# Gate one tile ahead of up in two gated MLPs

**Profiler page.** One profiled execution on the slowest core, in us unless ns is written; L12 is line 12 of the kernel. 1 busy time (PEld: TensorE's weight loads), 2 busy tenths in 40 slices (PEclk: granted clock), 3 DMA queues, 4 the chain that ended last, 5 costly groups with the idle time before them and its releaser, 6 DMA issues.

```text
span 93.3 us, 1691 instructions; the slowest of 8 cores (91.5 to 93.3 us)
## 1 busy us (share of the span) xinstructions
PE 81.3 (87%) x551; PEld 63.8 (68%) x551; DVE 71.2 (76%) x176; ACT 59.7 (64%) x125; POOL 34.2 (37%) x57
## 2 busy tenths in 40 slices
PE   5987998938899989599999999959979989999960
PEld 1334885724432778299999789949859865699950
DVE  5889758964968658798999899996854879539860
ACT  5407656099999787939999598883036283359500
POOL 6590596406386649103006553430405303000000
PEclk9999999999999999999999999999999999999999
DMA  1999899999993999601501506700000000000002
GB/s 33 155 145 185 273 314 349 253 243 287 343 376 117 195 259 232 109 7 47 121 0 40 129 0 167 175 5 0 0 0 0 0 7 0 0 4 7 0 20 93
DMA packets 6681, 10.93 MB, mean 117 GB/s; under 512 B 784, under 2 KB 4112, under 8 KB 6672
## 3 DMA queue, kind: packets, MB, share of 16 engines
q1 hardware_dynamic: 5120, 7.15, 27.4%
q0 software_dynamic: 1552, 3.67, 18.2%
HBM read 6.88 MB, written 0.26 MB: 77 GB/s over the span
## 4 chain that ended last, share of the span: by engine, by line
PE 50%; DMA 20%; ACT 11%; DVE 9%; SPq 3%; issue 3%; POOL 2%
PE bank L973 36%; DMA wfc_raw<-in_wfc 15%; PE bank L1029 4%; DMA down_raw<-grid 4%; PE bank L1160 3%; SPq L396 3%; PE bank L1142 3%; ACT probs L623 2%; DVE down_raw L743 2%; PE bank L1051 2%; ACT qst L618 1%; ACT wqk L629 1%; ACT in_full L572 1%; ACT wproj_hi L541 1%; POOL down_8bit L461 1%
## 5 line engine op out<-in xcount | busy, mean ns | idle before, releaser
L1029 PE MATMUL bank<-zeros_b 128*128 128x512 bf16 x33 | 10.4, 456 | 1.0 <-DVE zeros_b L749 1.0
L872 DVE TENSOR_REDUCE m<-bank 128x2 f32<-128x512 f32 (+1 forms) x12 | 7.6, 684 | 3.3 <-PE bank L1116 3.2
L478 POOL TENSOR_TENSOR rstd<-mv,neg_half 128x1 f32<-128x1 f32 x8 | 4.7, 582 | 10.3 <-DVE mv L780 10.1
L1142 PE MATMUL bank<-qst,kst 128*128 128x512 f32 x12 | 5.0, 469 | 2.4 <-ACT qst L618 1.9
L919 DVE SCALAR_TENSOR_TENSOR wfc_raw<-bank,columns,wproj_raw 128x256 f32<-128x256 f32 x12 | 5.6, 480 | 1.9 <-PE bank L973 1.6
L676 ACT ACTIVATE wproj_raw<-bank,columns 128x256 f32<-128x256 f32 x12 | 5.6, 471 | 1.8 <-PE bank L973 1.7
L623 ACT ACTIVATE probs<-bank 128x512 f32<-128x512 f32 x12 | 6.6, 598 | 0.3 <-PE bank L1142 0.2
L1029 PEld LDWEIGHTS bank<-zeros_b 128*128 128x128 bf16 x33 | 3.5, 114 | 4.7 <-issue 2.2
L973 PE MATMUL bank<-down_8bit,mid_hi 128*128 128x256 f32 x24 | 5.7, 289 | 1.0 <-POOL down_8bit L461 1.0
L519 POOL TENSOR_SCALAR_AFFINE_SELECT probs<-probs 128x512 f32<-128x512 f32 x6 | 4.3, 744 | 5.8 <-ACT probs L623 5.8
L684 ACT ACTIVATE mid_hi<-wfc_raw 128x256 fp32r<-128x256 f32 x12 | 5.0, 413 | 1.7 <-DVE wfc_raw L919 1.7
(11 more groups left out here) (236 smaller groups left out, 268.1 us busy)
## 6 DMA issues: line engine op xcount, KB each, us to landing
wfc_raw<-in_wfc SPq DMA_DIRECT2D x1, 1024.0 KB, 14.4
wproj_raw<-in_wproj SPq DMA_DIRECT2D x1, 1024.0 KB, 18.3
wfc_lo<-wfc_raw POOLq DMA_DIRECT2D x2, 512.0 KB, 5.9
gate_raw<-in_gate_w SPq DMA_DIRECT2D x1, 768.0 KB, 11.2
up_raw<-in_up_w SPq DMA_DIRECT2D x1, 768.0 KB, 16.1
down_raw<-in_down_w SPq DMA_DIRECT2D x1, 768.0 KB, 10.9
gate_raw<-grid POOLq DMA_DIRECT2D x2, 384.0 KB, 6.3
up_raw<-grid_up POOLq DMA_DIRECT2D x2, 384.0 KB, 3.4
```

Of the source, the lines that this page charges most:

```text
L478: pool.tensor_tensor(rstd[:, i, c:c + 1], v, neg_half[:, :], ALU.pow).then_inc(rstd_ok[i], 1)
L872: dve.reduce_max(dst, src, axis=AX_X).then_inc(max_ok[i], 1)
L1029: pe.matmul(bank(step, i)[:, :], zeros_b[:, :], zeros_b[:, :].unsqueeze(1).broadcast_to([P, 4, P]), start=True, stop=True)
L1142: ins = pe.matmul(b[:, :], keys, qst[:, 4 * g:4 * g + 4, tokens(min(i, 1))], start=True, stop=not masked)
```

**Old kernel.**

| what | us |
|---|---|
| time, median of 3 runs | 95.25 (95.21 to 95.31) |
| the profiled execution's own time | 94.98 |
| its span, slowest core (core 2) | 93.3 |
| spans of the eight cores | 91.5 to 93.3 |
| TensorE busy | 81.3 (87%) |
| VectorE busy | 71.2 (76%) |
| ScalarE busy | 59.7 (64%) |
| GpSimd busy | 34.2 (37%) |

**Computes.**

```python
x = x + attn_a(layernorm(x))      # attention with 16 heads, then an MLP with gelu
x = x + ffn(layernorm(x))         # first gated MLP  (steps gu, down)
x = x + attn_b(layernorm(x))      # attention with one head
x = x + ffn(layernorm(x))         # second gated MLP (steps gv, dv), same weights

def ffn(x):                       # x: 256 tokens x 256 features
    gate = silu((x @ fp8(gate_w)) * gate_scale)       # 256 x 768
    up   =       (x @ fp8(up_w))  * up_scale          # 256 x 768
    return ((gate * up) @ fp8(down_w)) * down_scale   # 256 x 256
```

**Change tried.** The fills are made in the order gate 0, gate 1, up 0, gate 2, up 1, gate 3, up 2, gate 4, up 3, gate 5, up 4, up 5. The first two of them now interleave their high and low products. The fill of a number keeps its bank (`FFN_BANKS` is not edited), so that the banks are filled in the order 0, 2, 1, 7, 5, 0, 3, 2, 1, 7, 5, 3. The counts that the other engines wait for follow the new order. The order of work on ScalarE and VectorE is as it was.

```diff
--- before.py
+++ after.py
@@ -73,6 +73,7 @@
 SELECTED = (0, 1)
 
 
+FFN_ORDER = (0, 2, 1, 4, 3, 6, 5, 8, 7, 10, 9, 11)
 FFN_BANKS = (0, 1, 2, 5, 7, 3) * 2
 BANK = {("tr1", 0): 0, ("tr1", 1): (1, 5), ("k", 0): 2, ("q", 0): (3, 4), ("selk", 0): 0, ("selq", 0): (5, 6, 7, 4),
         ("vp", 0): 2, ("sm", 0): (0, 1, 2, 3), ("sm", 1): (5, 6, 7, 4), ("sm", 2): (5, 6, 7, 4), ("mt", 0): (0, 1),
@@ -255,11 +256,17 @@
 
             return parts is None or parts[-1] == parts_of(step, i) - 1
 
+        def fill_order(step, i, parts):
+
+            if step in ("gu", "gv"):
+                return FFN_ORDER
+            return parts or range(parts_of(step, i))
+
         def counts(keys):
 
             at, reached = {}, [0, 0]
             for (step, i), parts in keys:
-                for r in parts or range(parts_of(step, i)):
+                for r in fill_order(step, i, parts):
                     at[(step, i, r)] = reached[half_of(step, i, r)]
                     reached[half_of(step, i, r)] += 1
             return at
@@ -357,7 +364,7 @@
             return {"wo": cur_ok[1], "out": cur_ok[4]}[step][i], 1
 
 
-        FILLS = [(s, i, r) for (s, i), parts in ITEMS if (s, i) in BANK for r in parts or range(parts_of(s, i))]
+        FILLS = [(s, i, r) for (s, i), parts in ITEMS if (s, i) in BANK for r in fill_order(s, i, parts)]
         before, held = {}, {}
         for s, i, r in FILLS:
             b = BANK[(s, i)][r] if isinstance(BANK[(s, i)], tuple) else BANK[(s, i)]
@@ -1274,16 +1281,14 @@
                         return [tuple([(bank(step, i, 2 * t + j)[:, 0:S], w8[n][:, k, P * t:P * t + P], part[:, k, :])
                                        for k in range(KT)] for part in (in_hi, in_lo))]
 
-                    for t in range(MT_FF):
-                        for j in range(2):
-                            emptied(step, i, 2 * t + j)
-                            if t > 0:
-                                both(ffn_tile(t, j), src, key)
-                        if t == 0:
-                            for j in range(2):
-                                high_products(ffn_tile(t, j), src)
-                            for j in range(2):
-                                low_products(ffn_tile(t, j), src, key)
+                    for r in FFN_ORDER[:2]:
+                        emptied(step, i, r)
+                        high_products(ffn_tile(r // 2, r % 2), src)
+                    for r in FFN_ORDER[:2]:
+                        low_products(ffn_tile(r // 2, r % 2), src, key)
+                    for r in FFN_ORDER[2:]:
+                        emptied(step, i, r)
+                        both(ffn_tile(r // 2, r % 2), src, key)
                 if step in ("down", "dv"):
 
                     n = FFN[{"down": "gu", "dv": "gv"}[step]]
```

**Predicted.** The prediction took the per-tile chain on three engines, ending in down, which TensorE makes in order, as what counts; 0.25 us (first MLP) plus 0.2 us (second) turn 95.25 into about 95.7 us, range 95.3 to 96.1.

**After the run.** The edit cost 1.7% of the run time.

The changed kernel takes 96.75 us (median of 4 runs, 96.15 to 96.97) beside 95.28 us before (95.21 to 96.07): a ratio of 1.0166, 95% interval 1.0128 to 1.0204, slower by about 1.5 us. The profiled execution took 96.84 us, with a span of 95.0 us on its slowest core, core 7.

The account below looks back on a forecast made before the run.

Parts of the forecast that it names:

- The wait and the 0.7 us delay: First MLP: the second pair of matmuls waits for ScalarE's read of bank 2, three pairs behind it, 0.7 us later.
- The delay alone is hidden: First MLP: TensorE had waited 0.98 us for down's weights, so the 0.7 us delay by itself costs nothing.
- Last rounded copy 0.2 to 0.3 us past its turn in the first MLP: End of the first MLP: products crowd, so the last rounded copy comes 0.2 to 0.3 us past its turn in down.
- the predicted 0.25: First MLP's term in the sum, 0.25 us, for the last rounded copy coming late for down.
- Second MLP 0.2 us longer: Second MLP: product 5 starts near 87.35 instead of 87.13, behind tile 3's remainder; down waits about 0.2 us longer.
- VectorE not held, time 95.1 us, as the way to the other side: Both MLPs: remainder does not hold VectorE, weights' wait hides the delay, product 5 starts at 87.02; 95.1 us; faster 0.08.
- The forecast of a slower kernel: Whole kernel: 95.25 becomes about 95.7 us; chance of slower 0.75, same 0.17, faster 0.08.
- two small terms: 0.25 us in the first MLP and 0.2 us in the second, both from down waiting for the last rounded copy.

**Why the prediction was right about the sign and wrong about the size.**

The main cause of the measured 1.5 us is a wait that the new order makes at the start of the first MLP: gate 1, now second in line, needs a bank that ScalarE reads only behind a table load. TensorE idles for 1.0 us on every core, and on five of the eight cores in the profiled execution its granted clock then fell to half for about 3 us; over four executions 16 of 32 core executions had a low mean clock, under 0.985. With banks exchanged between gate and up, so that gate 1 is made in a bank already free, which keeps the new order and takes the wait away, the kernel took 95.50 us beside 95.13 before (ratio 1.0027, interval 0.9992 to 1.0061). With the old order and a wait for that bank, 1.64 to 1.68 us long, it took 96.73 us (ratio 1.0191), as much as the changed kernel.

Below, a fill is the group of four matmuls that makes the gate or the up of one tile of 128 inner features in a PSUM bank. A product is VectorE's gate times up of a tile; the rounded copy (ScalarE) and the remainder (VectorE) are its high and low part, which TensorE takes in down.

- **The wait and the 0.7 us delay: right.** The prediction put TensorE 0.7 us behind at down; where the clock held, down's first matmul came 7.03 us after the first gate instead of 6.31.
- **"The delay alone is hidden" by the 0.98 us wait for down's weights: this step failed.** It took for granted that TensorE resumes at its old pace, and the sum had no term for the clock. Where the clock held, 0.69 to 0.72 us of that wait was still left, so there TensorE's own delay did fit. But on five of the eight profiled cores the pairs of matmuls took 0.43 us instead of 0.23 in windows with a granted clock of 0.50, and down began 8.53 to 8.56 us after the first gate. That is 2.2 us late, more than the 0.98 us (1.42 on half of the cores before) could hide. With the gap filled by five matmuls that bring nothing forward, the kernel took 95.89 us (ratio 1.0076): the clock alone costs 0.0090, about 0.86 us, uncertain by some 0.5 us, and so about half of the loss. Since the slowest of eight cores sets the time, one core at the lower clock can be enough. The Trainium skill, "TensorE: Matmul & The Clock Gate", section "Part 1: The HAM clock gate (the "warmup" mystery)", says that "the default state is throttled, and activity releases the throttle". The filled gap agrees with that: 3 of 80 core executions had a low mean clock instead of 16 of 32.
- **Last rounded copy 0.2 to 0.3 us past its turn in the first MLP: right mechanism, too small a size.** With the gap filled the whole first MLP was 11.31 us in the mean of eight cores against 10.75 before, 0.56 us instead of the predicted 0.25. The wait was 0.26 or 0.27 us on six of these eight cores, as forecast, but it cost more than itself: from the end of GpSimd's write of down's weights on, down took 3.18 to 3.20 us on these six and 2.55 us on the other two, as on all cores before the change. On one of the changed kernel's cores with a late copy, the remainder beside that write took 1.00 us instead of 0.41 and the last product stood behind it; the prediction counts no such lengthening. By the times, the gap filled against the wait gone (1.0076 against 1.0027) is 0.0049, or 0.47 us; the two intervals alone do not tell this from zero, the stage lengths do.
- **Second MLP 0.2 us longer: right in mechanism, close in size.** It took 9.20 to 9.25 us in all three kernels with the new order of fills and 9.05 to 9.09 us in both with the old one, 0.15 us. Product 5 starts 0.70 us after the last up's second half instead of 0.54, behind the remainder of tile 3.
- **VectorE not held, time 95.1 us, as the way to the other side: did not come.** In the second MLP of every core down's wait for the last copy grew from 0.16 or 0.17 to 0.31 us, behind the remainder that stood in front of the last product.

In sum, by the middles of the ratios: 0.86 us for the clock, 0.47 us for the delay and 0.26 us for the rest of the order (ratio 1.0027, of which the second MLP's 0.15 us shows in the traces), 1.6 us by the ratio 1.0166, where 0.45 us was forecast. The stage lengths give nearly the same on the cores whose clock fell: 0.93, 0.56 and 0.15 us. The forecast of a slower kernel was thus right by two small terms; the largest one was missing from it. Why the clock fell on some cores and held on others with the same wait stays open.

**What to carry to other kernels.**

When groups of matmuls (fills) change their order but keep their PSUM banks, check for each bank who reads its former content and when, above all where that reader stands behind a table load: a bank that came free just in time for the third fill is a wait for the second. A gap in TensorE can cost more than its own length: here the work behind it ran at half the clock on five of eight profiled cores, and a slack into which TensorE's own delay fitted (0.7 us late, 0.98 us of slack) could not take what followed (2.2 us late). Nor did that slack cover the other engines, which the gap delayed too: with the clock kept up, the stage was still 0.56 us longer. Starting one input of a pair earlier gained nothing here (ratio 1.0027 without the gap), as the other input then came later and the consumers took their work in a fixed order.

**What the runs showed of the hardware.**

TensorE's lower clock set in 1.3 us after the wait of 1.0 us had ended on core 7 (55.80 to 57.08) and 0.8 us after it on core 1 (54.47 to 55.28), when TensorE was fully busy again, and stayed for about 3 us. Before the change the same kernel had waits of 1.0 to 1.4 us for down's weights, in the same stage but behind 6.3 us of gate and up, and the clock held at 0.994 or more on all cores. So the length of one idle stretch did not decide it. What lay ahead differed, here eight matmuls of one column and two of 256; that this made the difference is not shown, and three of the eight cores held their clock with the same work and the same wait. Single dips also came elsewhere: at 6 to 12 us of the span on one core with the gap filled, and at 20 to 26 us on one core of the old order with the wait.

Where VectorE's remainder and GpSimd's write of down's weights overlapped, one of the two took longer: in the two cases shown it was the one that began second (a remainder of 1.00 us instead of 0.41, or a write of 1.06 instead of 0.83). The kernel before has this too, with a write of 1.11 us on four cores, but there the last product had started ahead of it. That the two share something is argued from these rows and was not tested alone.
